# First attention of a two-layer gated cross-attention block: values before transposes, transposes of both heads together

**Profiler page.** How to read it: one execution, slowest core, us unless ns; L and a number is a source line. 1 busy time by engine, 2 the same in 40 slices (tenths; PEclk the granted TensorE clock), 3 DMA queues, 4 the chain that set the end, 5 groups by cost and what they waited for, 6 DMA issues and landing times. The chain is left out here.

```text
span 1680.4 us, 33926 instructions
## 1 busy us (share of the span) xinstructions
PE 1445.3 (86%) x12036; PEld 1264.2 (75%) x12036; DVE 989.8 (59%) x2337; ACT 900.3 (54%) x2314; POOL 497.9 (30%) x529
## 2 busy tenths in 40 slices
PE   1899999999999999971999996136999999749998
PEld 0778888888887878761999996026888888639998
DVE  6455656565656555563444443564777777656666
ACT  3455445544554455431888885125888877622222
POOL 4112222232222222233656564750122112130000
PEclk9999999999999999985999998557999999869999
DMA  4211111111111110003766662118887787151100
GB/s 156 92 35 35 40 40 40 40 39 40 40 40 40 40 38 8 6 11 103 273 224 239 231 237 72 54 55 155 148 155 141 139 149 134 18 192 40 50 11 20
DMA packets 100331, 151.85 MB, mean 90 GB/s; under 512 B 25942, under 2 KB 86942, under 8 KB 99878
## 3 DMA queue, kind: packets, MB, share of 16 engines
q1 hardware_dynamic: 96070, 143.11, 31.9%
q0 software_dynamic: 4096, 6.57, 1.4%
HBM read 124.24 MB, written 41.91 MB: 99 GB/s over the span
## 5 line engine op out<-in xcount | busy, mean ns | idle before, releaser
L966 ACT ACTIVATE a_probs<-a_ps_scores,a_minus_max 100x361 f32<-100x361 f32 x256 | 144.7, 565 | 192.1 <-DVE a_minus_max L1029 192.1
L1590 DVE TENSOR_REDUCE a_minus_max<-a_ps_scores 100x1 f32<-100x361 f32 x256 | 133.2, 529 | 79.3 <-PE a_ps_scores L1416 77.3
L1029 DVE TENSOR_REDUCE a_minus_max<-a_ps_scores 100x2 f32<-100x722 f32 x128 | 116.2, 908 | 105.0 <-PE a_ps_scores L845 104.1
L1036 DVE COPY a_probsT<-a_ps_probsT 121x600 f32<-121x600 f32 x128 | 99.9, 780 | 131.4 <-PE a_ps_probsT L854 131.4
L1520 ACT ACTIVATE a_probs<-a_ps_scores,a_minus_max 100x361 f32<-100x361 f32 x256 | 147.1, 576 | 21.9 <-DVE a_minus_max L1590 20.9
L854 PE MATMUL a_ps_probsT<-identity,a_probs 100*121 100x100 f32 x768 | 142.9, 295 | 1.3 <-DVE a_probsT L1036 1.1
L854 PEld LDWEIGHTS a_ps_probsT<-identity,a_probs 100*121 100x121 f32 x768 | 100.4, 183 | 49.3 <-issue 32.6
L103 PE MATMUL a_ps_ring<-a_ctxT_hi,a_wk_hi 128*128 128x362 f32 x320 | 119.6, 374 | 11.6 <-DVE a_xn_plus_bo L1075 3.7
L1425 PE MATMUL a_ps_probsT<-identity,a_probs 100*121 100x100 f32 x768 | 121.4, 267 | 3.1 <-DVE a_probsT L1596 2.9
L1425 PEld LDWEIGHTS a_ps_probsT<-identity,a_probs 100*121 100x121 f32 x768 | 116.9, 187 | 7.0 <-issue 5.8
L103 PE MATMUL a_ps_ring<-a_wv_hi,a_ctxT_hi 128*121 128x512 f32 (+1 forms) x288 | 113.4, 394 | 0.4 <-DVE a_kT_lo L1610 0.2
(11 more groups left out here) (377 smaller groups left out, 4597.6 us busy)
## 6 DMA issues: line engine op xcount, KB each, us to landing
e_w_raw<-in_moe_w_dram SPq DMA_DIRECT2D x80, 512.0 KB, 6.5
a_keys_stacked<-keys_scratch SPq DMA_DIRECT2D x96, 181.0 KB
moe_x_scratch<-in_ctxT_dram SPq DMA_DIRECT2D x16, 1008.0 KB
a_ctx_raw<-in_ctxT_dram SPq DMA_DIRECT2D x33, 361.0 KB, 7.1
e_gate<-gates_scratch SPq DMA_DIRECT2D x4, 1600.0 KB, 7.0
keys_scratch<-a_kT_hi SPq DMA_DIRECT2D x16, 362.0 KB, 8.4
keys_scratch<-a_kT_lo SPq DMA_DIRECT2D x16, 362.0 KB, 9.2
e_x_rows<-moe_x_scratch SPq DMA_DIRECT2D x20, 256.0 KB, 2.8
```

The lines of the kernel that those rows point to most:

```text
L966: act.activation(probs[h % 4][:, 0:SC], s_ps[h % 2][0:S, 0:SC], ACT.Exp, bias=minus_max[:, h % 4:h % 4 + 1], accum_out=row_sum[:, local, h ...
L1029: dve.tensor_reduce(minus_max[:, h % 4:h % 4 + 2], s_both[0:S, :, 0:SC], AX.X, ALU.max, negate=True).then_inc(neg_max, 1)
L1036: dve.tensor_copy(pT[h // 2 % 2][:], t_both[0:KR, :, 0:KT * S].rearrange("k a (t s) -> k a t s", s=S))\
L1590: dve.tensor_reduce(minus_max[:, h % 4:h % 4 + 1], s_ps[score_bank(local, h)][0:S, 0:SC], AX.X, ALU.max, negate=True).then_inc(neg_max, 1)
```

**Starting point.**

| | before |
|---|---|
| median of 3 runs | 1681.12 us (1679.77 to 1681.75) |
| the profiled execution, its own time | 1682.11 us |
| its span in the trace | 1680.4 us |
| busy over the span: TensorE, VectorE, ScalarE, GpSimd | 86%, 59%, 54%, 30% |
| TensorE busy between 100 and 640 us (first attention) | 534.01 of 540.00 us |
| VectorE, ScalarE busy in the same stretch | 317.62, 270.73 us |
| mean granted TensorE clock in the same stretch | 1.00 |
| TensorE's waits in the same stretch, all there are | 3.2 us for an OP result on VectorE (6 times), 2.6 us for a Q result on VectorE (6 times) |

**Task.**

```python
q = (query @ Wq + bq).reshape(b, sq, N_HEAD, KEY_DIM)
k = (key @ Wk + bk).reshape(b, key.shape[1], N_HEAD, KEY_DIM)
v = (value @ Wv + bv).reshape(b, value.shape[1], N_HEAD, VALUE_DIM)
scores = jnp.einsum('bqhd,bkhd->bhqk', q, k) / TEMP
attn = jax.nn.softmax(scores, axis=-1)
out = jnp.einsum('bhqk,bkhd->bqhd', attn, v).reshape(b, sq, N_HEAD * VALUE_DIM)
out = out @ Wo + bo + residual
```

**Change tried.** On TensorE, a pair's values move from the end of the even step's jobs to directly behind the next scores, ahead of the transposes; the second head's transposes move from the odd step to the even one, directly behind the first head's; the jobs of both steps follow. On VectorE, the copy of the turned probabilities moves from the odd step to the even one, behind the reads of the step before. `LAG_T` is 2, `LAG_V` 3, `hpc` 2.

```diff
@@ TensorE, part() @@
-                    if name != "tail" and h % hpc == 0:
-                        scores_of(name, pair, local, h)
-                    if (back := lagged(name, local, h, LAG_T)) is not None:
-                        turn(name, pair, *back)
+                    if h % hpc == 0:
+                        if name != "tail":
+                            scores_of(name, pair, local, h)
+                        if (back := lagged(name, local, h, LAG_V)) is not None:
+                            values(name, pair, *back)
+                        for lag in (LAG_T, LAG_T - 1):
+                            if (back := lagged(name, local, h, lag)) is not None:
+                                turn(name, pair, *back)
                     for j in plan.of(name, pair, (local, h)):
                         job(name, pair, j)
-                    if (back := lagged(name, local, h, LAG_V)) is not None and back[1] % 2:
-                        values(name, pair, *back)
@@ VectorE, part() @@
                     if name != "tail" and h % 2 == 0:
                         maximum(pair, local, h)
-                    if (back := lagged(name, local, h, LAG_T)) is not None and back[1] % 2:
-                        copy_turned(pair, *back)
-
                     if h in (0, hpo) and (b := half_of(name, pair, local, h)) is not None:
                         invert_sums(b)
 
                     for j in plan.of(name, pair, steps(name)[n_step - 1]) if n_step else ():
                         read(name, pair, j)
+                    if h % hpc == 0 and (back := lagged(name, local, h, LAG_T - 1)) is not None:
+                        copy_turned(pair, *back)
```

**Estimate beforehand.** The prediction took TensorE to bound the first attention: 22 us from fewer changes of kind plus 5 us of vanished waits, less 16 us of new waits for exponents, about 11 us faster, giving 1670 us, range 1656 to 1684.

**Outcome.** Change in run time: -0.4%.

| | before | after |
|---|---|---|
| median of 10 runs | 1681.43 us (1676.26 to 1683.79) | 1673.99 us (1671.3 to 1678.14) |
| the profiled execution's span | 1680.4 us | 1675.0 us |
| TensorE busy between 100 and 640 us | 534.01 us | 524.22 us |
| two batches of the first attention, in the steady part of the trace | 86.4 us | 84.8 us |
| VectorE, ScalarE busy between 100 and 640 us | 317.62, 270.73 us | 341.80, 282.16 us |

After over before is 0.996, 95% interval 0.9947 to 0.9973: 7.4 us faster. (The length of two batches is the distance between the starts of the output projections of every second batch; from one pair of batches to the next it repeats within 0.2 us in each trace.) VectorE and ScalarE do 1 to 2% more instructions in the same 540 us (792 for 782, 759 for 744), because the batches come faster. Their busy time grew by more, by 24.2 and 11.4 us.

The account below looks back on a forecast made before the run.

Parts of the forecast that it names:

- TensorE sets the pace: First attention: TensorE busy 534.01 of 540.00 us, so only time leaving its own sequence, or a new wait in it, counts.
- The saving: TensorE, each head pair: one pair of changes between fp32r projections and fp32 work goes, about 0.17 us, 128 times, 22 us.
- The waits for OP and Q results: TensorE's waits for VectorE's reads: projections start 1.01 us later behind the scores, so most of 5.8 us vanish, 5 us.
- The price: Next scores wait for the second head's exponent, behind ScalarE's read of a later K: about 2 us per two batches, 16 us.
- Net 11 us: Whole kernel: 27 us gained less 16 us of new waits, about 11 us faster.
- The way to the other side: VectorE's copy and reads slip too; scores wait 0.3 us in all 128 pairs, 38 us for 16: 1692 us; slower: 0.13.

**Why the prediction was right in sign and range, and which step of it failed.**

The main cause of the measured 7.4 us: values that stood behind a K projection had a first weight load that K's matmuls did not cover; behind the scores, where some first load is uncovered anyway, they cost nothing extra. A step without waits fell from 4.73 to 4.55 us, about 0.18 us for each of 128 head pairs, 23 us of TensorE's time. (The named idle ahead of the weight loads of transposes and values says the same: 56.7 us before, 33.0 after.) Waits for projection results that are gone bring up to 12 us more. Most of it is given back, because both blocks of transposes and the values now stand ahead of K, and the next scores wait for an exponent that ScalarE takes only after it has read K: about 21 us. The ends of the stage take some 6 us more.

That the time came out inside the range is in part luck. The cause of the largest term was wrong while its size was right, and two other terms, of opposite sign, were both too small and largely cancel: the waits that vanish (5 forecast, up to 12 found) and the price (16 forecast, 21 found).

**TensorE sets the pace, and only its own sequence or new waits move the end.** Held for the steady part. TensorE was busy for 534 of 540 us before, and every difference between the kernels' two batches is found in TensorE's starts. VectorE and ScalarE were busy for 342 and 282 of 540 us after.

**The saving: one change of kind (from projections in fp32r to transposes or values in fp32, and back) less per head pair, 0.17 us, 22 us in all.** The size was right (0.18 us by the steps, 23 us), the reason was wrong. This is the step that failed. With the values alone moved, transposes still part K from V and the data type changes as often as before; yet a step without waits fell to 4.53 us and the kernel took 1655.39 us, 0.9827 of before (0.9803 to 0.985). With the transposes alone merged, the data type changes as often too, the step stayed at 4.73 us and the time at 0.9989 (0.9975 to 1.0003). So what went away is an uncovered weight load, not a change of data type. The prediction had read one gap, K to values (1.16 us from start to start), and named it after the wrong one of the things that change there. Scores use the array in halves by rows, values in halves by columns, the rest uses it undivided; this division changes four times per head pair in the two kernels with the step of 4.73 us, three times in the two with the shorter one, and where it changes, the first load starts with its matmul. The trace of the kernel before could have told: where the router's rank products, fp32 as well but undivided, stand behind K, they start 1.07 us behind it (343.31 to 344.38). The Trainium skill ("TensorE: Matmul & The Clock Gate", Part 2, Step-by-step) says that a weight load is pulled ahead of running matmuls where row groups do not conflict or where it goes to the background buffer. The trace agrees for transposes and V behind K (with the values alone moved, 430.60 for the transposes' load, 430.77 for the matmul) and shows a limit of it here: values behind K, and anything behind scores, begin their load with their matmul. The same page (Part 3, The mechanism) also has a sentence by which loads overlap with running matmuls only when the row group differs; the transposes behind K use rows 0 to 99 and K all 128, so they share rows, and their load overlaps all the same, so here the measurement decides against that sentence.

**The waits for OP and Q results (output and query projections, read by VectorE) vanish, 5 us.** Held, and somewhat more: where K had waited for such a result, in the odd batch's steps 10 and 11 and the even batch's steps 2 and 3, the two steps fell from 6.50 to 5.55 us and from 5.75 to 5.13 us, of which last 0.25 us are a new wait for an exponent (4.88 us with the exponents first). Without that wait, and less the 0.18 us that every pair of steps gained, it is about 1.5 us, at most 12 us for eight pairs of batches.

**The price: scores wait for the second exponent, 16 us.** The mechanism was right, the size too small: with the exponents ahead of the reads on ScalarE in the new order the waits went and the kernel took 1653.39 us, 0.982 of before (0.9791 to 0.985), and two batches 82.1 in place of 84.8 us: 2.7 us, which makes about 21 us for eight. The same edit in the old order gave 0.9994 (0.9976 to 1.0012). In the step that was worked out (even batch, h = 4) the forecast was 0.1 to 0.2 us of wait; it took 4.95 us where it takes 4.55 with the exponents first, so 0.40 us. The largest terms that were missing lie behind the exponent: its own instruction ends at 355.12, the reading of its row sum at 355.20, and the scores start 0.14 us behind that. Another 0.06 us are that K's reading starts 0.04 us behind K's end and the exponent 0.88, not 0.86 us, behind that reading. Per two batches the waits against that kernel are, in the even batch, 0.26 us for the head pair at h = 0 and 1 (0.5 forecast), 0.25 for the next (none forecast), 0.40 for each of those at h = 4 and h = 12 (0.1 to 0.2) and 0.44 at h = 14 (0.3), and in the odd batch 0.92 at h = 0 and 1 (0.8). The places were right but for the second.

**Net 11 us.** Measured 7.4 us. In the steady part two batches fell from 86.4 to 84.8 us, which times eight is 13 us; the rest is the ends of the stage, which the sum left out. The first batch's eight head pairs took 35.9 us before and 36.8 us after; it has no output projection of an earlier batch among its jobs. Behind the last scores 4 us of the lead were lost in the traces. With the old order in the last batch that loss was as large (the kernel took 1674.03 us, 0.9938 of before, 0.9915 to 0.9961), so TensorE's order there does not explain it. It goes with the granted clock: the stretch from the last scores to the next stage took 49.9 and 50.7 us in the two traces where the clock stayed up for 6 us behind those scores, 51.7 to 54.4 us in the five where it fell about when they ran, and one of these five has the old order and an unchanged median. Why it falls earlier stays open.

**The way to the other side** (0.3 us of wait in all 128 pairs, 1692 us) did not come: only 6 of the 16 head pairs of two batches wait. In the others more jobs stand between K and the next scores, and their steps are as short as with the exponents first.

**What to carry to other kernels.**

When a bound engine shows idle time ahead of one kind of block, ask what that block follows, and in how many ways the two differ: data type, rows, columns. Try the pieces of a reordering one by one: here one half brought all of the gain (0.9827) and the other half, added to it, turned most of it into a wait (0.996 together). Work that is put ahead of a job delays everything that a second engine does in order behind reading that job; before TensorE's order is changed, let the engine that feeds the critical result produce it before it drains what can wait. That edit was worth nothing in the old order (0.9994) and about 21 us in the new one. And a single trace's lead at the end of a stage can depend on when the granted clock fell in that execution.

**What the runs showed of the hardware.**

- The first weight load of transposes (100 x 121, fp32) behind a K projection (128 x 128, fp32r) starts 0.17 us ahead of its matmul; the first load of values (121 x 64) behind the same K starts with its matmul, 0.25 us behind the last K matmul. Behind scores (64 rows) both start uncovered, at 0.66 us from the scores' start, and transposes or V behind values start with their matmul too. In all these places the array's division (undivided, pairs of 64 rows, pairs of 64 columns) changes; whether the division itself makes the difference was not varied alone.
- Three transposes take 0.24 us to the next block where their first load was covered, 0.34 us where it was not.
- The end of an exponent with a row sum, for a waiting engine, is the end of the reading of that sum, 0.08 us behind the exponent's own; another 0.14 us pass until the scores start.
- The granted clock at the end of the stage fell to 0.50 about 15 us earlier after the change than before (728 against 743.5 us). In the 6 us ahead of the fall TensorE was busy for 1.08, 1.41 and 0.87 of each 2 us after; before, it had been busy for 1.25, 1.60 and 0.89 of each 2 us between 732 and 738 us, and kept its clock. In the old order with the exponents first, at an unchanged median, it fell about 6 us earlier than before (737 us).
